# A two-layer graph kernel: closing product on degree-scaled operands, 65 columns wide

**Profile.** The page is one execution under the profiler, slowest core; times in us unless marked ns, Lnnn a source line. Parts: engine busy times, 40 slices in busy tenths (PEclk is TensorE's granted clock), DMA queues, the critical chain, the costliest instruction groups (busy, mean ns, idle before and its releaser), DMA issues.

```text
span 970.8 us, 11142 instructions
## 1 busy us (share of the span) xinstructions
PE 926.8 (95%) x4992; PEld 378.6 (39%) x4992; DVE 191.2 (20%) x408; ACT 53.8 (6%) x105; POOL 1.7 (0%) x9
## 2 busy tenths in 40 slices
PE   4579999999999999999999999999999999999994
PEld 1123333444434434343433434334334343445652
DVE  1110021312202211111201101011011010047667
ACT  2101110000000000000000000000000000011110
POOL 0000000000000000000000000000000000000000
PEclk9999999999999999999999999999999999999997
DMA  9999999999999999999999999899899878799910
GB/s 364 396 422 421 421 421 421 421 421 414 421 422 374 394 381 380 401 377 356 402 369 401 363 360 383 299 408 371 307 404 415 312 263 297 279 372 394 424 80 22
DMA packets 50643, 353.21 MB, mean 364 GB/s; under 512 B 6308, under 2 KB 6308, under 8 KB 8356
## 3 DMA queue, kind: packets, MB, share of 16 engines
q1 hardware_dynamic: 49444, 350.41, 90.8%
q10 hardware_dynamic: 1152, 2.10, 0.6%
HBM read 350.39 MB, written 2.10 MB: 363 GB/s over the span
## 4 chain that ended last, share of the span: by engine, by line
PE 86%; DMA 9%; DVE 3%; SPq 1%; ACT 0%; issue 0%; DVEq 0%
PE psum L611 37%; PE psum L620 23%; PE psum L662 17%; DMA adj_slots<-in_adj 7%; PE psum L676 3%; PE psum L678 2%; DMA adj_slots<-in_u 2%; PE psum L728 2%; PE psum L634 1%; PE psum L731 1%; PE psum L709 1%; SPq L284 1%; SPq L273 0%; DVE feats L539 0%; DVE feats L531 0%
## 5 line engine op out<-in xcount | busy, mean ns | idle before, releaser
L611 PE MATMUL psum<-adj_slots,feats 128*64 128x512 f32 x1896 | 609.5, 598 | 27.7 <-DMA adj_slots<-in_adj 17.6
L662 PE MATMUL psum<-adj_slots,feats 128*64 128x512 f32 x808 | 354.0, 592 | 0.0
L611 PEld LDWEIGHTS psum<-adj_slots,feats 128*64 128x64 f32 x1896 | 200.4, 138 | 281.4 <-issue 236.5
L620 PE MATMUL psum<-adj_slots,feats 128*64 128x512 f32 x1088 | 255.0, 593 | 0.3 <-DVE feats L449 0.3
L620 PEld LDWEIGHTS psum<-adj_slots,feats 128*64 128x64 f32 x1088 | 96.5, 137 | 135.9 <-issue 134.6
L662 PEld LDWEIGHTS psum<-adj_slots,feats 128*64 128x64 f32 x808 | 110.1, 137 | 97.8 <-issue 97.8
L465 DVE TENSOR_TENSOR agg<-psum,agg 128x512 f32<-128x512 f32 (+1 forms) x49 | 33.8, 689 | 365.0 <-PE psum L620 268.3
L676 PE MATMUL psum<-adj_slots,feats 128*64 128x512 f32 x152 | 68.6, 594 | 1.3 <-DMA adj_slots<-in_adj 1.3
L678 PE MATMUL psum<-adj_slots,feats 128*64 128x512 f32 x152 | 68.7, 594 | 0.0
L440 DVE TENSOR_TENSOR norm_scratch<-psum,feats 128x256 f32<-128x256 f32 x16 | 6.8, 424 | 211.0 <-PE psum L634 211.0
L676 PEld LDWEIGHTS psum<-adj_slots,feats 128*64 128x64 f32 x152 | 20.2, 137 | 30.0 <-issue 22.1
(11 more groups left out here) (58 smaller groups left out, 202.2 us busy)
## 6 DMA issues: line engine op xcount, KB each, us to landing
adj_slots<-in_adj SPq DMA_DIRECT2D x330, 1024.0 KB, 10.0
adj_slots<-in_x SPq DMA_DIRECT2D x4, 512.0 KB, 14.8
adj_slots<-in_u SPq DMA_DIRECT2D x4, 512.0 KB, 15.6
out<-agg ACTq DMA_DIRECT2D x8, 256.0 KB, 5.2
w_par<-in_w SPq DMA_DIRECT2D x6, 16.0 KB, 17.0
w_lead<-in_w SPq DMA_DIRECT2D x2, 32.0 KB, 13.8
w_par<-in_b SPq DMA_DIRECT2D x2, 0.2 KB
```

The source lines that it names most:

```text
L611: yield nc.tensor.matmul(UP[k % 2][h * D:(h + 1) * D, :], feats[:, v.j * TPB + t, 0:D], blk[:, t, :], start=not seen[h], stop=not todo[h])
L620: yield nc.tensor.matmul(bank[h * D:(h + 1) * D, :], feats[:, v.j * TPB + t, D:2 * D], blk[:, t, :], start=not seen[h], stop=last and t == ...
L662: done = nc.tensor.matmul(LOW[k % 2], feats[:, v.j * TPB + t, D:2 * D], adj_slots[:, v.slot, t, :], start=not lows, stop=lows == lows_todo ...
```

**Old kernel.**

| what | value |
|---|---|
| time, median of three runs | 972.55 us (972.46 to 972.94) |
| time of the profiled execution, and its span | 972.55 us, 970.8 us |
| TensorE busy | 926.8 us (95%) |
| VectorE, ScalarE busy | 191.2 us (20%), 53.8 us (6%) |
| DMA | 353.21 MB, mean 364 GB/s |
| chain that ended last, by engine | TensorE 86%, DMA 9%, VectorE 3% |
| weight product in the page: L728 and L731 | 22.4 us and 17.6 us busy, 256 instructions each |
| copies of x1 into the operand by ScalarE: L378, L379 | 4.7 us and 4.6 us for eight each |

**Computes.**

```python
# layer 0: x1 = layernorm(x + adj @ (x * (u >= 0.1) / 0.9))
deg = clip(sum(adj, axis=1) + 1.0, 1.0)          # one number per node
h_neigh = (adj @ x1 + x1) / deg
z = concatenate([x1, h_neigh], axis=1) @ W + b   # W: 128 x 64
out = relu(z)
out = out / maximum(norm(out, axis=1), 1e-12)
x2 = layernorm(x1 + out)
```

**Change tried.**

- The operand of the closing product, x1 and the column sums of 512 nodes on 128 partitions, has x1 multiplied by the degree (at least 1). The product then gives deg times z, and L2 normalisation takes the factor out again; the floor of the norm is multiplied by the degree, which comes as a 65th column. The two products with 128 and 1 columns become one with 65.
- The self loop is added by GpSimd to the diagonal of the adjacency blocks in their slots (an identity on four squares of 128 x 128 for each of the 16 diagonal blocks), not by a second weight half.
- For the multiplication the degree row is needed on 64 partitions. For groups 1 to 4 a transfer issued by ScalarE spreads it; for groups 0, 5, 6 and 7 a matmul with a matrix that picks one row.
- ScalarE takes the ReLU out of PSUM and, for all groups but the last, the final scaling in eight instructions. VectorE multiplies the own half by the degree.
- The place of the weight product in the order of TensorE moves: to the end of the next group for groups 1 to 4, behind its second pair for groups 0, 5 and 6. VectorE's order of column sums and normalisation differs between these groups.
- The ten weight and bias transfers go from the load queue to ScalarE's, at steps 4 and 8.

```diff
-                if n == 8:
...
-                        sp.dma_start(w_par[agg:agg + D, par, 0:D], w[D:2 * D, :]).then_inc(w_loaded, 16)
...
-                    sp.dma_start(w_lead[:, 0, :], w[D, :].partition_broadcast(P)).then_inc(w_loaded, 16)
-                    sp.dma_start(w_lead[:, 1, :], w[0, :].partition_broadcast(P)).then_inc(w_loaded, 16)
-                if n == 8 + NB:
...
-                        sp.dma_start(w_par[own:own + 1, par, D:2 * D], b.unsqueeze(0)).then_inc(bias_loaded, 16)
...
+            for slot, used in diag:
+                pool.wait_ge(block_used, used)
+                for t in range(TPB):
+                    square = adj_slots[:, slot, t, t * P:(t + 1) * P]
+                    nc.gpsimd.tensor_tensor(square, square, ident[:, :], ALU.add).then_inc(diag_ready, 1)
...
+            def load_weights():
+
+                act.wait_ge(consts_made, 1)
+                for par in range(2):
+                    agg = slice(par * D, (par + 1) * D)
+                    own = slice((1 - par) * D, (2 - par) * D)
+                    act.dma_start(w_par[agg, par, 0:D], w[D:2 * D, :]).then_inc(w_loaded, 16)
+                    act.dma_start(w_lead[agg, par, :], w[D, :].partition_broadcast(D)).then_inc(w_loaded, 16)
+                    act.dma_start(w_par[own, par, 0:D], w[0:D, :]).then_inc(w_loaded, 16)
+                    act.dma_start(w_lead[own, par, :], w[0, :].partition_broadcast(D)).then_inc(w_loaded, 16)
+
+            def load_bias():
+
+                act.wait_ge(w_shifted, 1)
+                for par in range(2):
+                    own = (1 - par) * D
+                    act.dma_start(w_par[own:own + 1, par, 0:D], b.unsqueeze(0)).then_inc(bias_loaded, 16)
...
+                if k == W_STEP:
+                    load_weights()
+                if k == W_STEP + 4:
+                    load_bias()
...
             def finish(q):
 
+                act.wait_ge(z_done, q + 1)
+                nc.scalar.activation(rows_work.rearrange("p (r c) d -> p r c d", c=TPB), Z[q % 2][:, :, :, 0:D],
+                                     ACT.Relu).then_inc(positive, 1)
                 act.wait_ge(sq_ready, 2 * q + 1)
                 nc.scalar.activation(stat[:, 1, :], stat[:, 0, :], ACT.Sqrt).then_inc(norm_ready, 1)
                 act.wait_ge(centred, q + 1)
                 nc.scalar.activation(rows_squares, rows_work, ACT.Square).then_inc(squared, 1)
                 act.wait_ge(sq_ready, 2 * q + 2)
                 nc.scalar.activation(stat[:, 5, :], stat[:, 4, :], ACT.Sqrt).then_inc(norm_ready, 1)
-                act.wait_ge(result_ready, q + 1)
+                if q < PAIRS - 1:
+                    act.wait_ge(result_ready, q + 1)
+                    for t in range(PT):
+                        nc.scalar.activation(results[order[q]][:, t, :], rows_work[:, t, :], ACT.Copy,
+                                             scale=stat[:, 6, t:t + 1]).then_inc(scaled, 1)
+                    act.wait_ge(scaled, PT * (q + 1))
+                else:
+                    act.wait_ge(result_ready, q + 1)
                 act.dma_start(out[:, order[q] * PT * D:(order[q] + 1) * PT * D],
                               agg2[:, order[q], :]).then_inc(stored, 16)
 
-            for q, m in enumerate(order):
+            def send_degree(q):
+
+                act.wait_ge(agg_ready, 2 * q + 2)
+                if q >= 2:
+                    act.wait_ge(x1t_out, 2 * (q - 1))
+                for par in range(2):
+                    agg = par * D
+                    own = slice((1 - par) * D, (2 - par) * D)
+                    act.dma_start(spread_deg[q % 2][own, :],
+                                  operands[q % 2][agg:agg + 1, par, :].unsqueeze(1).to_broadcast([1, D, BLK])).then_inc(deg_sent, 16)
+
+            def copy_own(q):
+
                 act.wait_ge(x1t_done, q + 1)
                 if q >= 2:
                     act.wait_ge(z_done, q - 1)
-                nc.scalar.copy(operands[q % 2][D:2 * D, 0, :], X1T[D:2 * D, :]).then_inc(x1t_out, 1)
-                nc.scalar.copy(operands[q % 2][0:D, 1, :], X1T[0:D, :]).then_inc(x1t_out, 1)
+                for par in range(2):
+                    own = slice((1 - par) * D, (2 - par) * D)
+                    nc.scalar.copy(operands[q % 2][own, par, :], X1T[q % 2][own, :]).then_inc(own_copied, 1)
+
+            for q in range(PAIRS):
+                if q not in SPREAD_BY_PE:
+                    send_degree(q)
+                else:
+                    copy_own(q)
                 if q >= 1:
                     finish(q - 1)
             finish(PAIRS - 1)
...
-                z = psum[:, 2 * (q % 2):2 * (q % 2) + 2, :].rearrange("p r (c w) -> p (r c) w", w=2 * D)
                 own = feats[:, tiles, D + 1:2 * D]
+                floor = stat[:, 7, :].rearrange("p (r c) -> p r c", c=TPB)
                 dve.wait_ge(z_done, q + 1)
-                if q >= 1:
-                    dve.wait_ge(result_ready, q)
-                nc.vector.tensor_scalar(stat[:, 7, :], DEG, 1.0, None, ALU.max).then_inc(deg_read, 1)
-                dve.wait_ge(deg_read, q + 1)
-                then(nc.vector.reciprocal(stat[:, 7, :], stat[:, 7, :]))
-                then(nc.vector.tensor_tensor(rows_work, z[:, :, 0:D], wide(stat[:, 7, :], PT), ALU.mult))
-                nc.vector.tensor_tensor(rows_work, z[:, :, D:2 * D], rows_work, ALU.add).then_inc(z_read, 1)
+                dve.wait_ge(positive, q + 1)
+                nc.vector.tensor_scalar(floor, Z[q % 2][:, :, :, D], L2_EPS, None, ALU.mult).then_inc(z_read, 1)
+                then(nc.vector.tensor_tensor(rows_squares, rows_work, rows_work, ALU.mult))
+                then(nc.vector.tensor_reduce(stat[:, 0, :], rows_squares, AX.X, ALU.add))
                 dve.wait_ge(z_read, q + 1)
-
-                then(nc.vector.scalar_tensor_tensor(out=rows_squares, in0=rows_work, scalar=0.0,
-                                                    in1=rows_work, op0=ALU.max, op1=ALU.mult))
-                then(nc.vector.tensor_reduce(stat[:, 0, :], rows_squares, AX.X, ALU.add))
-
-                nc.vector.tensor_scalar(stat[:, 0, :], stat[:, 0, :], L2_EPS * L2_EPS, None,
-                                        ALU.max).then_inc(sq_ready, 1)
+                then(nc.vector.tensor_tensor(stat[:, 7, :], stat[:, 7, :], stat[:, 7, :], ALU.mult))
+                nc.vector.tensor_tensor(stat[:, 0, :], stat[:, 0, :], stat[:, 7, :], ALU.max).then_inc(sq_ready, 1)
                 dve.wait_ge(norm_ready, 2 * q + 1)
                 then(nc.vector.reciprocal(stat[:, 2, :], stat[:, 1, :]))
-                then(nc.vector.scalar_tensor_tensor(out=rows_work, in0=rows_work, scalar=0.0,
-                                                    in1=wide(stat[:, 2, :], PT), op0=ALU.max, op1=ALU.mult))
+                then(nc.vector.tensor_tensor(rows_work, rows_work, wide(stat[:, 2, :], PT), ALU.mult))
                 then(nc.vector.tensor_tensor(rows_work[:, :, 0], rows_work[:, :, 0], lead[:, tiles], ALU.add))
                 then(nc.vector.tensor_tensor(rows_work[:, :, 1:D], rows_work[:, :, 1:D], own, ALU.add))
                 then(nc.vector.tensor_reduce(stat[:, 3, :], rows_work, AX.X, ALU.add))
...
                 dve.wait_ge(norm_ready, 2 * q + 2)
-                then(nc.vector.reciprocal(stat[:, 6, :], stat[:, 5, :]))
-                nc.vector.tensor_tensor(results[order[q]], rows_work, wide(stat[:, 6, :], PT),
-                                        ALU.mult).then_inc(result_ready, 1)
+                if q < PAIRS - 1:
+                    nc.vector.reciprocal(stat[:, 6, :], stat[:, 5, :]).then_inc(result_ready, 1)
+                else:
+                    then(nc.vector.reciprocal(stat[:, 6, :], stat[:, 5, :]))
+                    nc.vector.tensor_tensor(results[order[q]], rows_work, wide(stat[:, 6, :], PT),
+                                            ALU.mult).then_inc(result_ready, 1)
...
+            def scale_own(q):
+
+                dve.wait_ge(x1t_done, q + 1)
+                if q in SPREAD_BY_PE:
+                    dve.wait_ge(deg_out, 1 + SPREAD_BY_PE.index(q))
+                    dve.wait_ge(own_copied, 2 + 2 * SPREAD_BY_PE.index(q))
+                    deg, x1t = DEG[q % 2], [operands[q % 2][(1 - par) * D:(2 - par) * D, par, :] for par in range(2)]
+                else:
+                    dve.wait_ge(deg_sent, 32 * sum(p not in SPREAD_BY_PE for p in range(q + 1)))
+                    deg, x1t = spread_deg[q % 2], [X1T[q % 2][(1 - par) * D:(2 - par) * D, :] for par in range(2)]
+                for par in range(2):
+                    own = slice((1 - par) * D, (2 - par) * D)
+                    nc.vector.scalar_tensor_tensor(out=operands[q % 2][own, par, :], in0=deg[own, :], scalar=1.0,
+                                                   in1=x1t[par], op0=ALU.max,
+                                                   op1=ALU.mult).then_inc(x1t_out, 1)
+
             for q in range(PAIRS):
```

(130 more changed lines are left out.)

**Forecast.** TensorE was taken to bound the closing stage, 13.86 us per group. About 8 us from weight products and 1 from weight transfers, less a 6.6 us longer tail, left some 2.3 us: 970.3 us, range 963 to 978.

**Effect.** The kernel now needs 1.9% more time.

The changed kernel takes 991.72 us (989.01 to 992.7) against 972.62 us of the kernel before: ratio 1.0189, 95% interval 1.0176 to 1.0202. It is 1.9% slower, 19.1 us, and outside the range of the forecast.

The account below looks back on a forecast made before the run.

Parts of the forecast that it names:

- The loop: Tail, through ScalarE and VectorE: ReLU, normalisation, own-half scaling, row sums, eight scalings, sending or copying; about 12.6 us against TensorE's 12.2.
- the transfer lands in time: Groups 1 to 4: degree broadcast priced by a 256 KB store's 5.2 us to land beside the loads.
- the bad case: Broadcast transfer at 8 us holds VectorE in groups 1 to 4, carries the lag into the tail, ends at 978 us.
- Shorter weight product: TensorE, closing stage: 32 instructions of 65 columns at 0.96 us, 1.7 us less per group, about 8 us in all.
- Shorter normalisation: VectorE, closing stage: normalisation falls from 7.08 us to about 5.6; two 0.7 us passes and a reciprocal leave.
- Weight transfers out of the load queue: Early load queue: leaving the weight transfers out may give about 1 us more.
- A tail that gives most back: Groups 5 to 7 to the end: stalls and added work make the tail 6.6 us longer; some 2.3 of 9 remain.

**Why the prediction was wrong.**

**Main cause.** The transfer that spreads the degree row in groups 1 to 4 takes up to 12.1 us to land (second of each pair: 10.1, 11.7, 12.1, 11.8), in a loop in which VectorE had other work for about 7 us after its issue; VectorE waits 18.2 us for it, and TensorE after VectorE. With the degree spread by a matmul in all groups and the order unchanged the kernel took 972.92 us, 18.8 less than 991.72 and level with the 972.62 of before; with no spread at all in those groups (that part of the result is then left out) it took 970.47 us. The loop by itself costs no such time. From the scaling of group 4 to the end the changed kernel takes 58.4 us and the one without the spread 58.0, so the loss lies in groups 1 to 4.

**The step that failed: the transfer lands in time.** The forecast took the store of 256 KB in the kernel before as its measure, 5.2 us to landing "beside the loads", put the transfer at no cost in the sum, and kept 8 us and 978 us for the bad case. The eight transfers took 7.6 to 12.1 us. The 5.2 us is a median of two kinds that holds for no store. The stores' line in the trace of the kernel before, whole and then by stretch (870 to 880, 895 to 910, 925 to 940 us), says:

```profile
DMA to landing us min/median/max: 2.0/5.2/9.2
...
DMA to landing us min/median/max: 9.2/9.2/9.2
...
DMA to landing us min/median/max: 8.3/8.3/8.3
...
DMA to landing us min/median/max: 2.0/2.0/2.0
```

Four stores issued while loads ran took 8.3 to 9.2 us, the four after the last load 2.0. The transfers of groups 1 to 4 all fall among the loads, so the like measure was 8.3 to 9.2, and the bad case was the likely one. It was undersized too, as the transfer's own shape came on top. That 8 us would cost a few us is borne out: with one row sent instead of 64, which landed in 7.3 to 8.4 us from group 2 on (5.4 and 6.2 in group 1), the kernel took 976.58 us in a single execution, near the 978 us that had been worked out for 8.

**Both reasons of the landing time.** One row beside the full load stream still took 7.4 us in the median; the 64 rows with that stream thinned out took 8.6 us for the pair, against 2.0 us of a store of as many bytes from 128 partitions. (The one row went in smaller pieces, so its share of the delay may have a part of its own; the stores beside loads and without them have one shape and size.) That small transfers wait among loads fits the Trainium skill ("DMA: Bandwidth & Descriptors", Queues, rings and completion order: each DMA engine takes turns between queues only after a whole packet); the traces agree as far as the store's 8.3 to 9.2 us beside loads against 2.0 without them go, but show no turns. For the own shape, the Trainium skill ("SBUF — State Buffer", Door 1: The DMA port swizzle) gives a port of SBUF about 27 GB/s; 128 KB out of one partition, so out of one port, would by it be an estimated 4.8 us before any fixed time. The 6.2 us of a first transfer and 8.6 us of the second, with the loads thinned out, agree with that order of size; no run here varied the source partition, so this stays an explanation and is not shown.

**Shorter weight product: right.** Forecast 0.96 us per group, measured 0.93 to 0.96 at full clock, against 2.64 before. Where the changed kernel's TensorE waits, four of its eight products take 2.0 us, at a granted clock of 0.50; only the last of the four stands in the chain.

**Shorter normalisation and the loop: right.** Forecast 5.6 us for the normalisation, measured 5.59; forecast 12.6 us for the loop of ScalarE and VectorE, measured 12.59 from one scaling of the own half to the next (910.43 to 923.02 us) in the kernel with no spread in groups 1 to 4.

**Weight transfers out of the load queue: right in direction, small in size.** About 1 us was put down; TensorE enters group 1 1.7 us earlier. Between 24 and 48 us the DMA engines move 421 GB/s where they moved 396. That move was not tried by itself, so it is not shown that it gave the whole 1.7 us.

**A tail that gives most back: the difference held by luck, as two errors cancel.** A tail 6.6 us longer was forecast against 9 us won before. With no spread in groups 1 to 4, TensorE ended the columns of group 5 at 914.47 us instead of 926.24, 11.8 us earlier, and from there to the end it took 53.9 us instead of 44.6, 9.4 longer. Both terms are 2.8 us larger than forecast, so the difference, 2.4 us, is close to the forecast's 2.3. (Some 1 us of both is the weight product of group 4, which now comes behind these columns.) With the pick matmul in all groups it was 8.3 us earlier and 6.9 longer. Left out of the tail was TensorE's clock: with no spread, having waited in the loop, it ran the last weight product in 2.01 us and two pick matmuls in 1.98 and 1.97 us, against 0.96 and 0.86 at full clock, some 3.3 us on the chain.

**What to carry to other kernels.**

A median time to landing is no price until it is split by what runs beside it: take the landing of transfers that were issued in the same stretch, under the same load. A transfer between two products of one group turns its latency into the period of the loop as soon as its issue waits for the result of the last one; 18.2 us of waiting came from eight transfers that moved 1 MB in all. In this kernel a broadcast from one partition to 64, which a matmul makes in 0.86 us, was better left to the matmul, and even then count what goes to the other engines: with it the whole change came out level, 972.92 us against 972.62.

**What the runs showed of the hardware.**

- A store of 256 KB lands in 2.0 us without loads beside it and, in the kernel before, in 8.3 to 9.2 us beside loads that move about 400 GB/s (7.0 to 8.3 us in the kernel with the pick matmul in all groups).
- Two transfers of one row to 64 partitions (256 KB together) take 8.5 to 8.6 us with almost nothing beside them, and keep the DMA engines some 70% busy meanwhile; one row of 2 KB takes 5.4 to 8.4 us beside the full load stream; the two delays do not add up in full (10.1 to 12.1 us for the pair's second).
- With no spread in groups 1 to 4, TensorE's granted clock fell after waits of 3.4 and 4.2 us near the end: it is 0.50 of full speed while two pick matmuls (1.98 and 1.97 us for 0.86) and the last weight product (2.01 us for 0.96) ran, the lower of its two levels (1.2 against 2.4 GHz), and 0.61 over the last 23.4 us. In the kernel before, the last weight product ran at a granted clock of 1.00, 1.6 us after the column products.
